# A DIN recommender kernel rebuilt on one transposed token copy and small TensorE tiles

**Trace summary.** One profiled execution on the slowest core, in us unless ns is written; L12 is line 12 of the kernel. 1 busy time (PEld: TensorE's weight loads), 2 busy tenths in 40 slices (PEclk: granted clock), 3 DMA queues, 4 the chain that ended last, 5 costly groups with the idle time before them and its releaser, 6 DMA issues.

```text
span 497.7 us, 8663 instructions
## 1 busy us (share of the span) xinstructions
PE 453.8 (91%) x2448; PEld 244.3 (49%) x2448; DVE 466.0 (94%) x544; ACT 338.7 (68%) x783; POOL 335.5 (67%) x137
## 2 busy tenths in 40 slices
PE   5099999999999999999999999999999999999954
PEld 4055545555455555555555555545555555555522
DVE  4964799999999999999999999999999999999794
ACT  5015777777778777787777877777777778777533
POOL 4700477777777778777787777777777877778781
PEclk9999999999999999999999999999999999999986
DMA  6046677777777777777767767777777777775310
GB/s 218 0 151 271 239 257 263 237 269 252 243 269 245 254 255 246 263 251 251 268 236 259 268 234 267 250 244 270 244 253 257 248 262 250 249 271 177 128 64 2
DMA packets 21747, 113.69 MB, mean 228 GB/s; under 512 B 4524, under 2 KB 4736, under 8 KB 21736
## 3 DMA queue, kind: packets, MB, share of 16 engines
q1 hardware_dynamic: 21364, 113.00, 66.1%
q10 hardware_dynamic: 372, 0.55, 0.4%
HBM read 113.12 MB, written 0.40 MB: 228 GB/s over the span
## 4 chain that ended last, share of the span: by engine, by line
PE 35%; DVE 30%; issue 25%; ACT 7%; DVEq 2%; DMA 1%; ACTq 0%
PE x L723 18%; DVE H L528 9%; PE x L736 8%; PE x L720 6%; ACT W L335 6%; DVE W1c L430 4%; DVE H L567 4%; PE sc L748 2%; DVE pooled L520 2%; DVE SM L511 2%; DVE SR L502 2%; DVE W1t L420 2%; DVE Cres L463 2%; DVE C L460 1%; DMA par<-in_params 1%
## 5 line engine op out<-in xcount | busy, mean ns | idle before, releaser
L632 POOL TENSOR_TENSOR PR<-X,SM 128x1792 f32<-128x1792 f32 x63 | 206.3, 3275 | 135.7 <-DVE SM L511 128.9
L723 PE MATMUL x<-XT,W 128*128 128x200 f32 x1024 | 247.8, 366 | 0.0
L723 PEld LDWEIGHTS x<-XT,W 128*128 128x128 f32 x1024 | 167.1, 193 | 47.3 <-issue 47.3
L358 ACT ACTIVATE G<-x 128x800 f32<-128x800 f32 x128 | 106.0, 828 | 122.0 <-PE x L723 122.0
L335 ACT ACTIVATE W<-W1c,big 128x128 f32<-128x128 f32 x512 | 155.7, 390 | 1.3 <-DVE W1c L430 1.3
L528 DVE SCALAR_TENSOR_TENSOR H<-x,ratio,G 128x800 f32<-128x800 f32 x128 | 130.9, 1022 | 15.1 <-ACT G L358 15.1
L520 DVE TENSOR_REDUCE pooled<-PR 128x1024 f32 (+1 forms) x63 | 125.0, 1985 | 0.0
L637 POOL TENSOR_TENSOR PR<-PR 128x768 f32<-128x768 f32 x63 | 114.5, 1817 | 4.9
L736 PE MATMUL x<-H,BD 128*64 128x400 f32 x512 | 101.3, 517 | 0.2 <-DVE H L567 0.2
L720 PE MATMUL x<-hot,cb 24*128 24x400 bf16 x256 | 87.9, 343 | 14.7 <-DVE H L528 12.4
L430 DVE TENSOR_TENSOR W1c<-W1t,Ws 128x128 f32<-128x128 f32 x64 | 90.4, 1414 | 0.1
(11 more groups left out here) (53 smaller groups left out, 73.3 us busy)
## 6 DMA issues: line engine op xcount, KB each, us to landing
X<-in_tokens_r SPq DMA_DIRECT2D x64, 896.0 KB, 4.5
XT<-in_tokens_t SPq DMA_DIRECT2D x64, 800.0 KB, 4.3
cb<-bias_parts SPq DMA_DIRECT2D x61, 6.0 KB
ZT<-in_heads SPq DMA_DIRECT2D x1, 512.0 KB, 6.6
bias_parts<-C SPq DMA_DIRECT2D x1, 384.0 KB, 2.7
par<-in_params ACTq DMA_DIRECT2D x1, 257.8 KB, 7.1
tT<-in_targets SPq DMA_DIRECT2D x1, 256.0 KB, 3.6
lens_i<-in_lens SPq DMA_DIRECT2D x1, 256.0 KB, 3.9
```

Source lines behind the costliest of these rows:

```text
L358: nc.scalar.activation(G1[:, a].rearrange("p (b c) -> p b c", b=2), x1[:, 2 * a:2 * a + 2, 0:BC], ACT.Silu).then_inc(silu1_ready, 1)
L632: nc.gpsimd.tensor_tensor(PR[:, k % RING].rearrange("p k (c f) -> p (k c) f", f=D), X[:, k % RING, :].rearrange("p (c f) -> p c f", f=D), ...
L723: last = mm(x1[:, bank, (u % 2) * UC:(u % 2 + 1) * UC], W1[:, k % 2, u, :], XT[:, k % RING, u * UC:(u + 1) * UC], start=False, stop=u % 2 ...
```

**Starting point.**

| what | value |
|---|---|
| time, median of 3 runs | 495.57 us (494.67 to 496.57) |
| profiled execution, span | 497.7 us |
| TensorE matmul busy | 453.8 us (91%) |
| VectorE busy | 466.0 us (94%) |
| ScalarE busy | 338.7 us (68%) |
| GpSimd busy | 335.5 us (67%) |
| DMA | 113.69 MB, mean 228 GB/s |

**Task.**

```python
B, L, D = (2048, 200, 16)
AH1, AH2 = (16, 8)
MH1, MH2 = (32, 16)

def dice(x, alpha):
    p = jax.nn.sigmoid(x)
    return p * x + (1.0 - p) * alpha * x

def din_attention(target, seq, length, p):
    t = jnp.broadcast_to(target[:, None, :], seq.shape)
    inp = jnp.concatenate([t, seq, t - seq, t * seq], axis=-1)
    h = dice(inp @ p['aW1'] + p['ab1'], p['aal1'])
    h = dice(h @ p['aW2'] + p['ab2'], p['aal2'])
    score = (h @ p['aW3'] + p['ab3'])[..., 0]
    mask = jnp.arange(L, dtype=jnp.int32)[None, :] < length[:, None]
    score = jnp.where(mask, score, 0.0)
    return jnp.einsum('bl,bld->bd', score, seq)

def mlp(x, p):
    h = dice(x @ p['mW1'] + p['mb1'], p['mal1'])
    h = dice(h @ p['mW2'] + p['mb2'], p['mal2'])
    return jax.nn.sigmoid(h @ p['mW3'] + p['mb3'])
...
emb = jnp.concatenate([user_emb, pool1, target1_emb, pool2, target2_emb], axis=1)
return mlp(emb, p)
```

**Change tried.** Only the transposed tokens are loaded (X, in a ring of six). GpSimd builds the users' weights for layer 1 and for the product of layer 1's linear part with layer 2's weights (24 columns a user), and eight SyncE copies spread them into a zeroed block layout W; six more copies bring the bias parts, one the tokens, one the mask. Layer 1 runs as matmuls on 64 x 64 pieces of the array, and its gate is the Silu alone: the linear part of the gate goes into layer 2 as matmuls of the tokens with the combined weights (64 x 32 pieces). The second gate's output is multiplied by the mask on GpSimd. The scores are computed by TensorE on 32 x 64 pieces so that each of a group's 16 feature partitions holds a copy, and VectorE multiplies PSUM scores with the transposed tokens and sums along them, one operation of 200 columns for each of 8 users a group, with the sum written into pooled. The setup and the heads are rewritten for these layouts (not shown), and the loops are written out instead of being loops on the chip.

```diff
...
-            def load_bias(t, r):
-                sp.dma_start(cb[:, r, :], bias_dram[bass.ds(t, 1), :].rearrange("o (k m) -> (o k) m", m=P)
-                             ).then_inc(cb_in[r], 16)
...
-            def expand(t, k, g):
-
-                nc.scalar.activation(
-                    W1[:, k % 2, :, g * AH1:(g + 1) * AH1],
-                    W1c[:, k % 2, :].rearrange("p (u h) -> p u h", u=NU),
-                    ACT.Identity, scale=big[:, C_G8 + g:C_G8 + g + 1]).then_inc(w_ready, 1)
...
-            def user_products(t, k):
-
-                nc.vector.tensor_tensor(
-                    W1t[:, k % 2, :].rearrange("p (v u h) -> p v u h", u=2, h=AH1),
-                    R[:, R_W1 + 3 * AH1:R_W1 + 4 * AH1].unsqueeze(1).unsqueeze(1).to_broadcast([P, NU // 2, 2, AH1]),
-                    tT[:].rearrange("p (v tu) -> p v tu", v=NU // 2)[:, :, bass.ds(t * 2, 2)].unsqueeze(3)
-                    .to_broadcast([P, NU // 2, 2, AH1]),
-                    ALU.mult).then_inc(w_mul, 1)
-
-            def user_weights(t, k):
-
-                dve.wait_ge(w_mul, t + 1)
-                nc.vector.tensor_tensor(
-                    W1c[:, k % 2, :].rearrange("p (u h) -> p u h", u=NU),
-                    W1t[:, k % 2, :].rearrange("p (u h) -> p u h", u=NU),
-                    Ws[:].unsqueeze(1).to_broadcast([P, NU, AH1]), ALU.add).then_inc(w_add, 1)
...
-            def scores_back(t, k, rnd):
-
-                dve.wait_ge(s_evac, t + 1)
-                if tiles_before(t, k, rnd, 2):
-                    dve.wait_ge(sm_ready, t - 1)
-                nc.vector.transpose(SR[:, k % 2, :], SCb[:, k % 2, :]).then_inc(st_done, 1)
-
-            def masked(t, k, rnd):
-
-                if rnd is None and k == 0:
-                    dve.wait_ge(mk_done, 2)
-                dve.wait_ge(st_done, t + 1)
-                if tiles_before(t, k, rnd, 2):
-                    dve.wait_ge(prod_ready, t - 1)
-                nc.vector.tensor_tensor(
-                    SM[:, k % 2, :].bitcast(I32).rearrange("p (a k r) -> p a k r", a=NA, k=KC),
-                    MK[:, bass.ds(t * TS, TS)].rearrange("p (a k r) -> p a k r", a=NA, k=KC),
-                    SR[:, k % 2, :].bitcast(I32).rearrange("p (k b r) -> p b k r", k=KC, r=QJ)[:, 0:NA],
-                    ALU.bitwise_and).then_inc(sm_ready, 1)
-
-            def sum_tokens(t, k, folded):
-
-                dve.wait_ge(fold_ready, folded)
-                nc.vector.reduce_sum(pooled[:, bass.ds(t * (QJ * D), QJ * D)],
-                                     PR[:, k % RING, 0:KC + 1].rearrange("p k c -> p c k"), AX_X).then_inc(pooled_done, 1)
...
-            def weigh(t, k, rnd, done):
-
-                pool.wait_ge(x_in[k % RING], loads(k, rnd))
-                pool.wait_ge(sm_ready, t + 1)
-                if tiles_before(t, k, rnd, RING):
-                    pool.wait_ge(pooled_done, t - (RING - 1))
-                nc.gpsimd.tensor_tensor(
-                    PR[:, k % RING].rearrange("p k (c f) -> p (k c) f", f=D),
-                    X[:, k % RING, :].rearrange("p (c f) -> p c f", f=D),
-                    SM[:, k % 2, :].unsqueeze(2).to_broadcast([P, TS, D]), ALU.mult).then_inc(prod_ready, 1)
-                pool.wait_ge(prod_ready, done)
-                nc.gpsimd.tensor_tensor(PR[:, k % RING, 1:KC], PR[:, k % RING, 1:KC], PR[:, k % RING, KC + 1:],
-                                        ALU.add).then_inc(fold_ready, 1)
...
+            def load_x(t):
+                sp.dma_start(X[:, t % RX, :], tokens_t[t]).then_inc(x_in[t % RX], 16)
+
+            def load_bias(t):
+                k = t % RC
+                for r in range(2):
+                    sp.dma_start(cb[64 * r:64 * r + 2 * PARTS, k, 0:256],
+                                 C3a[2 * t:2 * t + 2, :, r]).then_inc(cb_in[k], 16)
+                for b in range(2):
+                    for c in range(2):
+                        sp.dma_start(cb[64 * b:64 * b + 2 * PARTS, k, 256 + 64 * c:320 + 64 * c],
+                                     C3b[2 * t + c:2 * t + c + 1, b]).then_inc(cb_in[k], 16)
+
+            def spread_weights(t):
+                k = t % RW
+                sp.wait_ge(wc_ready, t + 1)
+                for g in range(NG):
+                    sp.dma_start(W[16 * g:16 * g + 16, k, :, g % 4, :],
+                                 Wc[16 * g:16 * g + 16, t % 2, :].rearrange("p (m n) -> p m n", m=3)).then_inc(w_in[k], 16)
+
...
+            def load_mask(t):
+                sp.dma_start(M2[:, t % RM, :],
+                             mask_dram[2 * t:2 * t + 2].rearrange("c (n m) -> (c n) m", m=HC).unsqueeze(1)
+                             .to_broadcast([16, AH2, HC])).then_inc(m_in[t % RM], 16)
...
+            for s in range(NT):
+                if s + 2 < NT:
+                    if s + 2 >= RC:
+                        sp.wait_ge(x2_done, s + 3 - RC)
+                    load_bias(s + 2)
+                    spread_weights(s + 2)
+                if s + 1 < NT:
+                    if s + 1 >= RM:
+                        sp.wait_ge(sc_done, s + 2 - RM)
+                    load_mask(s + 1)
+                if s + 3 < NT:
+                    if s + 3 >= RX:
+                        sp.wait_ge(ttr_done, s + 4 - RX)
+                    load_x(s + 3)
+                if 8 <= s < 16:
+                    load_users(s - 8)
...
+            for s in range(NT + 1):
+                for a in range(2):
+                    if s < NT:
+                        act.wait_ge(l1_done, 2 * s + a + 1)
+                        if s >= 2:
+                            act.wait_ge(x2_done, s - 1)
+                        nc.scalar.activation(G1[:, s % 2, a].rearrange("p (n m) -> p n m", n=2), x1[:, :, 0:W2C],
+                                             ACT.Silu).then_inc(silu1_done, 1)
+                    if a == 0 and s >= 1:
+                        t = s - 1
+                        act.wait_ge(x2_done, t + 1)
+                        if t >= 2:
+                            act.wait_ge(h2_done, t - 1)
+                        nc.scalar.activation(G2[:, t % 2].rearrange("p (n m) -> p n m", n=2), x2[:, :, 0:W2C],
+                                             ACT.Silu).then_inc(silu2_done, 1)
+
+            for n in range(2):
...
+            for s in range(1, NT + 2):
+                t = s - 1
+                if t < NT:
+                    dve.wait_ge(silu2_done, t + 1)
+                    if t >= 2:
+                        dve.wait_ge(hm_done, t - 1)
+                    nc.vector.scalar_tensor_tensor(
+                        out=H2[:, t % 2].rearrange("p (b m) -> p b m", b=2), in0=x2[:, :, 0:W2C],
+                        scalar=ratio[:, A_2:A_2 + 1], in1=G2[:, t % 2].rearrange("p (b m) -> p b m", b=2),
+                        op0=ALU.mult, op1=ALU.add).then_inc(h2_done, 1)
+                t = s - 2
+                if t >= 0:
+                    dve.wait_ge(sc_done, t + 1)
+                    for u in range(NU):
+                        a, b, c = u // 4, u // 2 % 2, u % 2
+                        last = nc.vector.scalar_tensor_tensor(
+                            out=junk[:, u], in0=sc[:, 2 * c + a, b * L:b * L + L], scalar=1.0,
+                            in1=X[:, t % RX, u * L:u * L + L], op0=ALU.mult, op1=ALU.mult,
+                            accum_out=pooled[:, t * NU + u:t * NU + u + 1])
+                    last.then_inc(ttr_done, 1)
...
+            def user_weights(t):
+                if t >= 2:
+                    pool.wait_ge(w_in[(t - 2) % RW], 16 * NG * ((t - 2) // RW + 1))
+                    pool.wait_ge(wc_ready, t - 1)
+                of_users = tT[:].rearrange("p (v t c) -> p t v c", v=4, c=2)[:, t].unsqueeze(1)
+                wide = [P, AJ, 4, 2]
+                nc.gpsimd.tensor_tensor(
+                    Wt[:, t % 2, :].rearrange("p (j v c) -> p j v c", v=4, c=2), of_users.to_broadcast(wide),
+                    Dall[:, 1, :].unsqueeze(2).unsqueeze(3).to_broadcast(wide), ALU.mult).then_inc(wt_ready, 1)
+                pool.wait_ge(wt_ready, t + 1)
+                nc.gpsimd.tensor_tensor(
+                    Wc[:, t % 2, :].rearrange("p (j u) -> p j u", u=NU), Wt[:, t % 2, :].rearrange("p (j u) -> p j u", u=NU),
+                    Dall[:, 0, :].unsqueeze(2).to_broadcast([P, AJ, NU]), ALU.add).then_inc(wc_ready, 1)
...
+            for t in range(NT):
+                pool.wait_ge(m_in[t % RM], 16 * (t // RM + 1))
+                pool.wait_ge(h2_done, t + 1)
+                if t >= 2:
+                    pool.wait_ge(sc_done, t - 1)
+                nc.gpsimd.tensor_tensor(Hm[:, t % 2], H2[:, t % 2], M2[:, t % RM], ALU.mult).then_inc(hm_done, 1)
+                if t + 3 < NT:
+                    user_weights(t + 3)
...
+            def weights(t, r, u, lo, hi):
+                return W[64 * r:64 * r + 64, t % RW, lo:hi].rearrange("p m g (k u) -> p (m g k) u", u=NU)[:, :, u]
+
+            def layer1(t, a):
+                k = t % RC
```

(269 more changed lines are left out.)

649 lines of the change are left out of this document (230 added, 419 removed).

**Predicted.** SyncE's issue of 16 copies a tile was taken to bound the kernel at about 6.8 us a tile: 25 for the setup + 64 x 6.8 + 20 for the heads = 480 us, range 425 to 590.

**After the run.** The kernel now needs 56.0% more time.

| | before | after |
|---|---|---|
| time, median of 4 runs each | 496.07 us | 775.97 us (774.84 to 779.37) |
| ratio after / before | | 1.5604, 95% interval 1.5511 to 1.5697 |
| profiled span | 497.7 us | 777.4 us |
| TensorE matmul busy | 453.8 us (91%) | 471.9 us (61%) |
| VectorE / ScalarE / GpSimd busy | 466.0 / 338.7 / 335.5 us | 240.2 / 165.4 / 188.3 us |

What follows compares the result with a forecast made beforehand.

Steps and rivals of the forecast that it cites:

- 16 copies at 0.42 us each, 6.7 us: SyncE's issue of 16 copies a tile instead of 3, 6.7 us, so SyncE binds at about 6.8 with gaps.
- The sum of the forecast: Whole kernel: 25 for the setup + 64 x 6.8 + 20 for the heads = 480 us.
- The rival that was named: SyncE: six bias copies a tile at 0.78 us each, 8.9 us a tile, about 615 us; slower had chance 0.45.
- the nearest row: Earlier SyncE copies, SBUF to SBUF on few partitions: 4.67 us for six, 0.78 us each.
- the cheap row: The 0.42 us a copy at which the forecast priced all 16 SyncE copies of a tile.
- TensorE's 6.2 us a tile: TensorE per tile: layer 1 1.8, linear part up to 1.8, layer 2 and scores 1.6, bias passes about 1 us.
- a condition of the forecast: TensorE's 6.2 us a tile held if all column groups and row groups run side by side.
- VectorE's eight products: VectorE: eight 200-column products a tile, about 0.38 us each, 3.0 us; with one gate 4.0.
- GpSimd's 800 columns: GpSimd per tile: about 1.5 us for 800 columns, from 3.3 us for 1792, plus small weights; not binding.

**Why the prediction was wrong.**

The forecast was a faster kernel, 480 us in a range of 425 to 590. Measured were 776 us, 1.56 times the time of before: the direction and the range were both wrong.

**The main cause** is SyncE's issue of 16 copies for each of the 64 tiles. They run back to back without a wait, 10.87 us in an undisturbed tile and 11.25 us on the mean, and this queue fills 698 us of the 777 us span; each tile's first matmul starts about 1.9 us after the issue of its last weight copy begins, and such a copy lands after 1.8 us. With the eight weight and six bias copies left out after the first three tiles, and all computing instructions kept, the kernel took 405 us. Moving four of the 16 to ScalarE's queue gave 629 us, one more copy at the same bytes 824 us, and weight copies of a third of the size 763 us. The time follows the number of issues on the one queue, and hardly their size.

**The step that failed** is the term "16 copies at 0.42 us each, 6.7 us". The mechanism was right, since SyncE was forecast to bind, but the price was taken from a single copy of 256 KB in the setup of the kernel before (0.42 us). In the new loop the token and mask copies cost 0.59 us, the weight copies 5.19 / 8 = 0.65, the bias copies 0.70 and 0.72: 10.87 us with gaps instead of 6.8, 4.1 us a tile or 260 us in all. The sum of the forecast with the measured term, 25 + 64 x 10.87 + 20 = 741 us, comes close; the rest is a longer setup and end (about 46 and 33 us). That 64 x 10.87 us agrees with the 698 us of the loop is partly luck: 62 steps of it issue the 16 copies, at 11.25 us on the mean.

**The rival that was named** had the right row, six small copies from SBUF to SBUF on few partitions in 4.67 us or 0.78 us each, but it gave that price to the six bias copies alone and came to 8.9 us a tile, 615 us. The eight weight copies are of the same kind, and they make up nearly half of the queue. With 14 copies at 0.78 us and two at 0.42 the row gives 11.8 us a tile, nearer to the 10.87 us measured than 6.7 is; it was the better row, and it was put aside.

**Why the chances were set as they were**: faster was given 0.5 although the nearest row spoke for slower. Pricing the new copies by the cheap row was the choice that decided the direction.

**What the prediction had right, or too high.** TensorE's 6.2 us a tile were an overestimate: with the copies left out, the tile takes 5.14 us with its waits, all at a granted clock of 1.00 in the steady stretch. That small pieces of the array run side by side, by rows and by columns, was a condition of the forecast, and it held: 16 float32 instructions of 200 columns on four 64 x 64 pieces take 0.85 us, 0.21 us for a round of four, about what one took before on the whole array (0.94 us for four), and the 16 weight loads of 0.19 us each ahead of them take 0.71 us together. The Trainium skill, in TensorEngine Tiling (Array Packing), Key Properties, says that different tiles can execute weight loads and matmuls in parallel, and this trace agrees. VectorE's eight products were put at 3.0 us; they come every 0.29 us in the trace, 2.3 us together, with the sum written by a further 0.08 us record that overlaps the next product. GpSimd's 800 columns took 1.71 us against 1.5 forecast. So the redesign saved on every engine as expected; with 14 of the 16 copies left out, and so with the first tiles' weights and biases throughout, it took 18% less than before (405 against 496 us). That is what the design could be worth at most without other changes.

**What is not the cause.** TensorE's lower clock, 0.77 on the mean, came with its idle times: it was 1.00 once the copies, and with them the idle times, were gone. It cannot set a period in which the issuing queue never waits. Nor are the DMA engines full: they were busy 33% of the steady stretch.

**What stays open** is what makes an issue cost 0.33 us in one place and 0.59 us in another. The copy of 800 KB of transposed tokens took 0.33 us as a rule in the kernel before, and 0.59 us in the new one. With the small copies left out one token copy that started 0.36 us after the copy ahead of it took 0.33 us, while those that started 0.04 us after took 0.57 us or more. A price of following at once behind another copy does not explain it alone, since in the kernel before a copy of 896 KB that started 0.04 us behind a bias copy took 0.34 us (start us, us, copies):

```profile
34.62 0.41 SPq L278 DMA_DIRECT2D cb<-bias_parts  x1
35.07 0.34 SPq L275 DMA_DIRECT2D X<-in_tokens_r  x1
```

Open too is why single weight copies took up to 1.8 us, and whether a loop on the chip instead of the written-out one changes the price; neither was tested.

**What to carry to other kernels.**

Count the copies that each queue issues in a period, price them by rows of the same kind (same memories, few partitions, back to back), and compare the sum with the period: this queue does not show as busy, and here it set the time while the fullest engine, TensorE, was busy 61% of it. A layout that spares work on the engines but needs many small copies to assemble pays, as here, for each issue and hardly for its bytes. Where a forecast depends on one price and two rows disagree, take the one nearest in kind, for all the copies that it fits.

**What the runs showed of the hardware.**

- A copy occupied the sequencer that issued it for 0.33 to 0.75 us as a rule (a few weight copies for up to 1.8 us), nearly whatever it carried. In the new loop and its variants, with the gaps between copies of a group counted in, 400 KB took 0.62 us, 12 KB on 16 partitions 0.65, 4 KB on 16 partitions 0.62 and bias copies of 0.8 KB 0.72; a copy of 800 KB took 0.59. The Trainium skill, in DMA: Bandwidth & Descriptors, Issuing engines are not separate DMA queues, says that issuing from several engines saves only the time on the sequencer, usually small against the transfer. Here it was not small: a weight copy took 0.65 us to issue and landed 1.8 us after its issue began, and while transfers overlapped, the issues on one queue followed one another.
- Two queues issuing at once: SyncE's eight weight copies rose from 5.43 us on the mean (5.19 to 6.40) to 5.87 (5.12 to 6.73) in the run in which ScalarE issued four copies a tile; whether the second queue is the reason was not tested.
- With idle times of 3.0 to 4.3 us a tile TensorE's granted clock averaged 0.77, and identical groups took 0.87 or about 1.55 us; with the idle times gone it stayed at 1.00, the 2.4 GHz level.
